# Normalisation of x and router rows moved to GpSimd, shared blocks added straight into X, in a four-layer attention and MoE kernel

## The chip, the cores and the metric

One core of one Trainium2 chip. The metric is the device time of one execution, in microseconds (us); the median of three runs is shown, and one execution was recorded by the hardware profiler. The engines are TensorE (PE), VectorE (DVE), ScalarE (ACT), GpSimd (POOL) and SyncE (SP, which here only issues DMAs).

## What is computed

A stream x of 16 sequences of 256 tokens of 128 numbers (f32) passes two layers. In layer 0 an ALiBi attention with a causal mask stands between two runs of a block that holds an attention over all keys (16 heads of 8) and a top-1 MoE; each adds half or all of itself to x. In layer 1 a top-2 MoE with shared experts stands on both sides of a banded attention. What matters here, cut from the reference:

```python
def _layernorm(x, g, b):
    mu = jnp.mean(x, axis=-1, keepdims=True)
    var = jnp.var(x, axis=-1, keepdims=True)
    return (x - mu) * jax.lax.rsqrt(var + EPS) * g + b
...
hn2 = _layernorm(x, ln2_g, ln2_b).reshape(-1, h)
logits = hn2 @ gate_w + gate_b
idx = jnp.argmax(logits, axis=-1)
mid = jax.nn.relu(jnp.einsum('th,ehf->etf', hn2, w1) + b1[:, None, :])
y = jnp.einsum('etf,efh->eth', mid, w2) + b2[:, None, :]
moe = y[idx, jnp.arange(hn2.shape[0])]
```

In layer 1 each token goes to its two best experts, weighted by their gates, and to eight shared experts, whose sum enters with 0.25 / 8.

## The kernel before

Nine phases follow one another, with a barrier between them: attention `full` (16 items of one sequence each); MoE; attention `causal` and then `full` (32 items); MoE; a route phase; MoE of layer 1; attention `band` (16 items); MoE of layer 1 with the 32 shared blocks ahead of the 71 routed ones; a final phase that adds the expert outputs to x and stores it.

**An attention phase** is written out by hand: `for i in bodies: for u in range(8)`, on each engine. Body i works on several items at once, each at another stage: x of item i+1 is combined (line 404 or 396) and its mean and variance taken (412, 417) in unit 4 on VectorE, and GpSimd takes the reciprocal roots (437 to 445; two in a row for `full`); item i is normalised in unit 0 on VectorE (454), turned and projected by TensorE in units 1 and 3; GpSimd "cuts" the f32 q and k into three bf16 parts (973, 974, 976), which SyncE stores and loads again as operands; item i-2 has its scores made by TensorE (1290) and their maximum taken by VectorE (1137, 1139), two heads a unit, over one pair of PSUM banks, so that the next scores wait for the maximum; at the next body's start `cast_max` turns the maxima to bf16 (1125, in `band` behind 1122) for TensorE to turn (1342); item i-3 and i-4 have the scores again (1308), their exponents on ScalarE (1003) and the values (1326); in unit 6 VectorE divides item i-4 (1178, 1180); item i-5 is added to x (1195, 1199, 1201) in unit 2, its router statistics are taken in unit 3 (503, 512), its roots on GpSimd (523, 527), and in unit 5 VectorE writes its normalised router rows (541).

**Routing.** Item i-6 is turned and multiplied with the router weights; VectorE picks the experts in units 2 to 4 (`choices`) and the slots in units 6 and 7 (`take_slots`, 654 to 684; in `band` with the gates, 669 to 681): the slot number is a sum of f32 numbers (672), which line 684 casts to int32. GpSimd then copies the token names into the rows (714) and scatters the rows with indirect DMAs (702; two an item in layer 0, four in layer 1). Each engine works in the order in which its program stands: what stands behind a waiting instruction waits too.

**The MoE phase** (`moe_phase`) takes blocks of 128 rows: SyncE loads one (1690), TensorE turns it and multiplies it with the expert's weights (1737, 1753), ScalarE and VectorE work between, VectorE copies the product out of PSUM (1652) and GpSimd scatters it to `outs` in DRAM (1705). Shared blocks take rows whose destinations were stored in DRAM during the first phase (8 DMAs of `shared_rows` on SyncE's queue).

**The final phase** loads for each of 16 items three tensors (two experts' outputs and the shared one, 1783) on ScalarE's queue, 5 items deep, adds them on VectorE (1796 four times, 1801), and SyncE stores x (1808).

Of the kernel before, what the change touches and what calls it, by code (L numbers as in the profile page):

```python
# [51 lines left out]
SHARED_PIECES = 8  # L52
# [212 lines left out]
def load_behind(nc, c, t, sp, i):  # L265
# [17 lines left out]
    if 6 <= i < 6 + SHARED_PIECES:  # L283
        rows = TOKENS // SHARED_PIECES
        at = (i - 6) * rows
        sp.dma_start(c.rows[SHARED + at:SHARED + at + rows, :], t["shared_rows"][at:at + rows, :]).then_inc(c.prefilled, 16)
# [62 lines left out]
class Front:  # L349
# [4 lines left out]
    def __init__(self, ph, c, terms, twice):  # L354
        self.c, self.terms, self.twice = c, terms, twice
# [30 lines left out]
    def combine(self, nc, dve, b, r):  # L386
# [12 lines left out]
        if self.terms > 1:  # L399
# [48 lines left out]
    def normalise(self, nc, dve, b):  # L448

        dve.wait_ge(self.rs_steps.sem, self.rs_steps.after(b, 7 if self.twice else None))  # L450
# [7 lines left out]
class Route:  # L458


    def __init__(self, ph, c, layer, deep=DEEP):
# [13 lines left out]
        self.place, self.slot = ph.sb("place", [P, 2, E]), ph.sb("slot", [P, 2, 2])  # L475
        self.placed, self.at_next = ph.sb("placed", [P, 2, 2, E]), ph.sb("at_next", [P, 2, E])
        self.over_sum, self.ex_next = ph.sb("over_sum", [P, 2]), ph.sb("ex_next", [P, 2])
        self.choice_parts, self.slot_parts = (7, 5) if layer else (3, 4)
# [9 lines left out]
        self.slots = ph.chain("slots", 7 if layer else 5)  # L488
# [41 lines left out]
    def normalise(self, nc, dve, b, r, src):  # L530
# [3 lines left out]
        dve.wait_ge(self.rs_steps.sem, self.rs_steps.after(b))  # L534

        if begun(b - 2):
            dve.wait_ge(*self.sent(b - 2))
            if self.layer:
                dve.wait_ge(self.shared_out.sem, self.shared_out.after(b - 2))
        for t in range(2):  # L540
            ins = nc.vector.tensor_scalar(self.rows[:, r, t, 0, 0:D], src(t), self.mv[:, t, 0:1], self.rs[:, 1, t:t + 1],
# [102 lines left out]
    def take_slots(self, nc, dve, b, r, bank, part):  # L644
# [21 lines left out]
        if part == 2:  # L666
# [4 lines left out]
            for k in range(self.k):  # L671
                ins = nc.vector.reduce_sum(self.slot[:, :, k], self.placed[:, k, :, :], AX)
# [10 lines left out]
        if part == self.slot_parts - 1:  # L683
            ch.step(nc.vector.tensor_copy(self.idx[:, r, :, 0:self.k], self.slot[:, :, 0:self.k]))
# [31 lines left out]
    def scatter_shared(self, nc, sp, b, r):  # L716
# [7 lines left out]
        if isinstance(b, int) and b == 0:  # L724
            sp.wait_ge(self.c.prefilled, 16 * (1 + SHARED_PIECES))
# [87 lines left out]
def attention_phase(nc, c, t, n, parts):  # L813
# [5 lines left out]
    with ExitStack() as ctx:  # L819
# [57 lines left out]
        bodies = range(-1, items + 6)  # L877
# [87 lines left out]
        def _(pool):  # L965
            def cut(g):
# [138 lines left out]
        def _(dve):  # L1105
            def x_of(g):
                s = g % SEQS
                return c.X[:, 2 * s:2 * s + 2, :]

            def stream(g, k):  # L1110

                return a1[:, k, :] if run_of(g).kind.full else x_of(g)[:, k, :]

# [28 lines left out]

            def normalise(g):

                if g >= 1:
                    dve.wait_ge(nT_done.sem, nT_done.after(g - 1))
                run_of(g).f.normalise(nc, dve, g % SEQS)
# [36 lines left out]
            def add_out(g):  # L1184
# [19 lines left out]
            def statistics(g):  # L1204

                run = run_of(g)
                dve.wait_ge(run.add_steps.sem, run.add_steps.after(g % SEQS))
                run.rt.statistics(nc, dve, g % SEQS, lambda k: stream(g, k))
# [20 lines left out]
            for i in bodies:  # L1229
                for u in range(8):  # L1230
# [4 lines left out]
                    if u == 0 and alive(i):  # L1235
                        normalise(i)
# [15 lines left out]
                    if u == 5 and routed(i - 5):  # L1252
                        routed(i - 5).normalise(nc, dve, (i - 5) % SEQS, (i - 5) % DEEP, lambda k: stream(i - 5, k))
                    if u == 6:
# [199 lines left out]
def route_phase(nc, c, t, n):  # L1454

    with ExitStack() as ctx:
        ph = Phase(nc, ctx, n, c.stale)
        f = Front(ph, c, 1, False)
# [117 lines left out]
def moe_phase(nc, c, t, n, layer, shared):  # L1576
# [8 lines left out]
    with ExitStack() as ctx:  # L1585
# [47 lines left out]
        def _(dve):  # L1633
            expert = {}
            for i in steps:
# [11 lines left out]
                if alive(i):  # L1647

                    dve.wait_ge(down_done.sem, down_done.after(i))
                    if i >= 4:  # L1650
                        dve.wait_ge(*moved(y_out, i - 4))
                    nc.vector.tensor_copy(y[:, i % 4, :], y_ps[i % 2]).then_inc(y_taken.sem, 1)  # L1652
# [31 lines left out]
        def _(sp):  # L1684
            def load(b):
                if b < shared:
                    at = SHARED + b * P
                else:
                    at = sp.value_load(c.table[0:1, 0, b - shared:b - shared + 1], min_val=0, max_val=SLOTS - P)
                sp.dma_start(x_in[:, b % TURN, :], c.rows[bass.ds(at, P), :]).then_inc(x_landed[b % TURN].sem, 16)  # L1690
# [253 lines left out]
```

## Time and profile before

| | before |
|---|---|
| median of 3 runs (lowest, highest) | 2230.12 us (2229.45, 2231.81) |
| profiled execution | 2230.55 us, span 2228.8 us |
| busy, share of the span | PE 1807.1 (81%), PEld 1349.5 (61%), DVE 1358.6 (61%), ACT 1066.9 (48%), POOL 845.8 (38%) |
| mean granted TensorE clock | 0.927 |

The span runs from the first to the last instruction. PEld is the loading of weights into TensorE, beside its matmuls. A busy share is a mean over phases whose limits differ, so it does not tell what ends last in any of them. Phases, by the first instructions of each: `full` from 15.9 us, MoE 358.7, `causal` and `full` 455.4, MoE 1062.3, route 1160.4, MoE 1296.1, `band` 1510.3, MoE 1890.1, final 2195.5.

### The profile page before, as it was taken

Reading aid. Unit: us, or ns where it says so; the run is one execution under the profiler, and the core shown is the slowest. Engines: PE = TensorE matmul, PEld = TensorE weight load, DVE = VectorE, ACT = ScalarE, POOL = GpSimd, SP = SyncE. Lnnn points to the kernel's source line nnn. Section 1 sums busy time; section 2 is a strip of 40 time slices with the busy share of each in tenths; the row PEclk is TensorE's granted clock in tenths of the full one; section 3 lists DMA queues with packets and bytes.
Section 4 is the critical chain, followed back from the end, with each engine's and each line's share of the span. In section 5 each row is a group of like instructions: output and inputs, shape, how many; then the busy total and the mean of one; then the engine's idle time right before and its main releaser. Section 6 shows DMA issues by size and latency. Waiting matters only on the chain. (4 is left out here: it accounts for less than half of the span.)

```text
span 2228.8 us, 52504 instructions
## 1 busy us (share of the span) xinstructions
PE 1807.1 (81%) x18974; PEld 1349.5 (61%) x19000; DVE 1358.6 (61%) x3967; ACT 1066.9 (48%) x1898; POOL 845.8 (38%) x1156
## 2 busy tenths in 40 slices
PE   2788785949999988875879979994988994999991
PEld 1344445925555544443878869991445542999991
DVE  4799963226666789985228834444688874234445
ACT  1677662415655677764336634441444442234440
POOL 4445523432222444542336723332244434333330
PEclk9899987969999999998889989995999996999996
DMA  5455411234444344330224211113444421111115
GB/s 136 105 152 139 125 51 50 59 89 101 107 105 104 93 104 107 95 94 22 58 66 114 87 50 50 49 43 101 98 118 112 114 81 51 42 49 50 49 48 158
DMA packets 221221, 190.96 MB, mean 86 GB/s; under 512 B 26129, under 2 KB 195217, under 8 KB 220826
## 3 DMA queue, kind: packets, MB, share of 16 engines
q1 hardware_dynamic: 193112, 150.69, 26.9%
q0 software_dynamic: 14208, 29.52, 4.0%
q10 hardware_dynamic: 13650, 7.41, 1.1%
q8 instruction: 158, 2.59, 0.5%
q14 instruction: 93, 0.76, 0.1%
HBM read 102.94 MB, written 88.88 MB: 86 GB/s over the span
## 5 line engine op out<-in xcount | busy, mean ns | idle before, releaser
L1003 ACT ACTIVATE prob<-ps 128x1024 f32<-128x1024 f32 (+2 forms) x512 | 454.4, 887 | 316.4 <-PE ps L1308 313.6
L1139 DVE TENSOR_REDUCE m<-ps 128x4 f32<-128x1024 f32 (+1 forms) x384 | 417.0, 1086 | 127.1 <-PE ps L1290 119.0
L1705 POOL DMA_INDIRECT outs<-y,x_in x252 | 241.8, 960 | 473.3 <-DVE y L1652 472.7
L1737 PE MATMUL ps<-xT,ws 128*128 128x128 f32 x2896 | 363.6, 277 | 4.1 <-ACT xT L1673 2.0
L1737 PEld LDWEIGHTS ps<-xT,ws 128*128 128x128 f32 x2896 | 351.6, 194 | 3.5 <-issue 1.1
L1639 DVE TENSOR_TENSOR hidT<-sg,ps 128x512 f32<-128x512 f32 x174 | 119.7, 688 | 296.1 <-ACT sg L1661 296.1
L1753 PE MATMUL ps<-w,hidT 128*128 (+1 forms) x2016 | 267.0, 276 | 1.2 <-DVE hidT L1639 1.2
L1290 PE MATMUL ps<-k,q 48*128 48x256 bf16 (+2 forms) x2304 | 192.5, 257 | 77.7 <-DVE m L1139 69.8
L1326 PE MATMUL ps<-prob,v 128*32 128x256 f32 (+4 forms) x4608 | 251.4, 338 | 0.3
L1753 PEld LDWEIGHTS ps<-w,hidT 128*128 128x128 f32 x2016 | 245.6, 192 | 1.7 <-issue 1.6
L1661 ACT ACTIVATE sg<-ps 128x512 f32<-128x512 f32 x174 | 103.9, 597 | 273.8 <-PE ps L1737 273.8
L1290 PEld LDWEIGHTS ps<-k,q 48*128 48x128 bf16 (+1 forms) x2304 | 67.8, 96 | 223.3 <-DVE m L1139 114.6
L1308 PE MATMUL ps<-q,k 55*128 55x256 bf16 (+2 forms) x2304 | 186.3, 249 | 13.1 <-DMA q<-mT 5.8
L1137 DVE TENSOR_REDUCE m<-ps 128x2 f32<-128x256 f32 (+1 forms) x256 | 130.7, 553 | 103.9 <-PE ps L1290 103.9
L1326 PEld LDWEIGHTS ps<-prob,v 128*32 128x32 f32 x4608 | 125.5, 111 | 63.7 <-issue 23.1
L1275 PE MATMUL ps<-mask,idb 128*128 128x320 bf16 x512 | 118.4, 314 | 38.4 <-DVE m L1139 31.3
L1652 DVE COPY y<-ps 128x128 f32<-128x128 f32 x252 | 72.3, 287 | 118.8 <-PE ps L1757 116.5
L1308 PEld LDWEIGHTS ps<-q,k 55*128 55x128 bf16 x2304 | 83.3, 95 | 96.8 <-issue 63.4
L1745 PE MATMUL ps<-idf,x_in 128*128 128x128 f32 x252 | 71.0, 282 | 60.6 <-DMA x_in<-rows 60.6
L1273 PE MATMUL ps<-mask,idb 128*128 128x256 bf16 x512 | 102.6, 283 | 20.3 <-DVE m L1137 15.0
L1646 DVE COPY ws<-w 128x512 f32 x220 | 92.0, 420 | 38.6 <-issue 28.4
L1666 ACT ACTIVATE hidT<-ps 128x512 f32<-128x512 f32 x78 | 46.6, 598 | 98.3 <-PE ps L1737 94.6
(300 smaller groups left out, 3032.6 us busy)
## 6 DMA issues: line engine op xcount, KB each, us to landing
parts<-part SPq DMA_DIRECT2D x128, 192.0 KB
q<-parts SPq DMA_DIRECT2D x128, 192.0 KB, 3.4
k<-parts SPq DMA_DIRECT2D x128, 192.0 KB, 4.3
x_in<-rows SPq DMA_DIRECT2D x252, 66.0 KB, 1.9
parts<-part SPq DMA_DIRECT2D x128, 128.0 KB
parts<-part SPq DMA_DIRECT2D x128, 64.0 KB
w<-in_w SPq DMA_DIRECT2D x16, 384.0 KB
A<-outs ACTq DMA_DIRECT2D x48, 128.0 KB, 3.3
```

Source lines behind the costliest of these rows:

```text
L1003: nc.scalar.activation(prob[:, unit % 4, :, 0:width], second_ps[:, :, 0:width], ACT.Exp, scale=SCALE).then_inc(exp_done.sem, 1)
L1137: ins = nc.vector.reduce_max(m[:, qt, :, u], first_ps[:, :, at:at + kind.keys[qt][1]], AX)
L1139: ins = nc.vector.reduce_max(m[:, :, :, u], first_ps[:, :, 0:kind.first_width].rearrange("p h (t k) -> p t h k", t=2), AX)
L1275: nc.tensor.matmul(ps[:, h, 0:kind.width], c.idb[:, :], c.mask[:, at:at + kind.width], start=True, stop=False)
L1290: ins = nc.tensor.matmul(first_ps[:, h, at:at + count], c.q[half, r, u, qt * P:(qt + 1) * P], c.k[half, r, u, lo:lo + count], start=kind.f ...
L1308: ins = nc.tensor.matmul(second_ps[:, h, at:at + count], c.k[half, r, u, kt * P:(kt + 1) * P], c.q[half, r, u, lo:lo + count], start=kind. ...
L1326: ins = nc.tensor.matmul(pv_ps[32 * h:32 * h + 32, to:to + count], c.v[:, g % VDEEP, kt, 4 * j + h, :], prob[:, (2 * j + h // 2) % 4, h % ...
L1639: nc.vector.tensor_tensor(hidT[:, (i + 1) % 2, :], sg[:, (i + 1) % 2, :], up_ps[(i + 1) % 2][1], ALU.mult).then_inc(hid_done.sem, 1)
L1661: ins = nc.scalar.activation(sg[:, (i + 1) % 2, :], up_ps[(i + 1) % 2][0], ACT.Silu)
L1705: nc.gpsimd.indirect_dma_start(out=c.outs[:, :], out_offset=bass.IndirectOffsetOnAxis(ap=x_in[:, i % TURN, D:D + 1].bitcast(I32), axis=0), ...
L1737: ins = nc.tensor.matmul(up[w][:, f * P:(f + 1) * P], weights[:, f * P:(f + 1) * P], xT[:, (i + 1) % 4, :], start=bool(layer), stop=bool(l ...
L1753: ins = nc.tensor.matmul(y_ps[i % 2], hidT[:, i % 2, f * P:(f + 1) * P], c.w[:, bass.ds(e * stride + (ups * FF + f * D), D)], start=f == 0 ...
```

## The change

- `Front.normalise` and `Route.normalise` issue on GpSimd, behind its own roots; waits that guard the buffers move with them, and VectorE's `combine`, `add_out` and `statistics` get waits on the normalisation before, whose inputs they overwrite.
- On GpSimd the x of item i+1 is normalised before the cut of item i (in bodies 0 and 1 behind it); the rows of item i-5 behind their roots. The scatter of item i-7 stands first in a body (before, that of item i-6 stood last). Router rows wait for the scatter three items back, not two; the name copy for three back, not one.
- `take_slots` parts 1 to 3 move from units 6 and 7 of a body to unit 1 of the next; the sum is written to the int32 tile directly, and the cast goes (in the route phase too). The phase gets one more body.
- Shared blocks: their product is added to `c.X` by VectorE, without `outs`, the indirect DMA or the destinations; `shared_rows` goes. The final phase loads two tensors an item, 8 deep.

The diff, cut to its core:

```diff
@@ Front.combine
+        if self.read_by_pool and b >= 1:
+            dve.wait_ge(self.n_ready.sem, self.n_ready.after(b - 1))
         for t in range(2):
             ins = nc.vector.bn_stats(...)
@@ Front.normalise
-    def normalise(self, nc, dve, b):
+    def normalise(self, nc, pool, b):
...
-            ins = nc.vector.tensor_scalar(out, self.c.X[:, 2 * b + t, :], self.mv[:, t, 0:1], rs, ALU.subtract, ALU.mult)
+            ins = nc.gpsimd.tensor_scalar(out, self.c.X[:, 2 * b + t, :], self.mv[:, t, 0:1], rs, ALU.subtract, ALU.mult)
@@ Route.normalise (on pool in place of dve)
+        if begun(b - self.deep):
+            pool.wait_ge(*self.sent(b - self.deep))
         if begun(b - 2):
-            dve.wait_ge(*self.sent(b - 2))
...
-            ins = nc.vector.tensor_scalar(self.rows[:, r, t, 0, 0:D], src(t), ...)
+            ins = nc.gpsimd.tensor_scalar(self.rows[:, r, t, 0, 0:D], src(t), ...)
@@ Route.take_slots
             for k in range(self.k):
-                ins = nc.vector.reduce_sum(self.slot[:, :, k], self.placed[:, k, :, :], AX)
+                with nc.allow_low_precision(reason="one whole number and zeros are added"):
+                    ins = nc.vector.reduce_sum(self.idx[:, r, :, k], self.placed[:, k, :, :], AX)
...
-            ch.step(nc.vector.tensor_copy(self.idx[:, r, :, 0:self.k], self.slot[:, :, 0:self.k]))
@@ attention_phase, gpsimd
+            def normalise(g):
+                run_of(g).f.rsqrt(nc, pool, g % SEQS)
+                if g >= 1:
+                    pool.wait_ge(nT_done.sem, nT_done.after(g - 1))
+                run_of(g).f.normalise(nc, pool, g % SEQS)
             for i in bodies:
+                if routed(i - 7):
+                    routed(i - 7).scatter(nc, pool, (i - 7) % SEQS, (i - 7) % DEEP)
                 if routed(i - 5):
                     routed(i - 5).rsqrt(nc, pool, (i - 5) % SEQS)
+                    routed(i - 5).normalise(nc, pool, (i - 5) % SEQS, (i - 5) % DEEP, lambda k: stream(i - 5, k))
                 if alive(i + 1) and i not in (0, 1):
-                    run_of(i + 1).f.rsqrt(nc, pool, (i + 1) % SEQS)
+                    normalise(i + 1)
                 if alive(i):
                     cut(i)
                 if i in (0, 1):
-                    run_of(i + 1).f.rsqrt(nc, pool, (i + 1) % SEQS)
+                    normalise(i + 1)
                 if routed(i - 6):
-                    routed(i - 6).name_rows(nc, pool, (i - 6) % SEQS, (i - 6) % DEEP, 1)
-                    routed(i - 6).scatter(nc, pool, (i - 6) % SEQS, (i - 6) % DEEP)
+                    routed(i - 6).name_rows(nc, pool, (i - 6) % SEQS, (i - 6) % DEEP, DEEP)
@@ attention_phase, vector: add_out and statistics
+                    if s >= 1:
+                        dve.wait_ge(run.rt.rows_ready.sem, run.rt.rows_ready.after(s - 1))
@@ attention_phase, vector: the units
-                    if u == 0 and alive(i):
-                        normalise(i)
+                    if u == 1:
+                        take_slots(i - 7, 1, 2, 3)
...
-                    if u == 5 and routed(i - 5):
-                        routed(i - 5).normalise(nc, dve, ...)
                     if u == 6:
                         take_slots(i - 6, 0)
                         if alive(i - 4):
                             divide_out(i - 4)
-                        take_slots(i - 6, 1)
-                    if u == 7:
-                        take_slots(i - 6, 2, 3, 4)
@@ moe_phase, vector (and SyncE's and GpSimd's loops begin their part at block `shared`)
+                if 0 <= i < shared:
+                    dve.wait_ge(down_done.sem, down_done.after(i))
+                    nc.vector.scalar_tensor_tensor(c.X[:, i, :], y_ps[i % 2], 0.25 / E, c.X[:, i, :], ALU.mult,
+                                                   ALU.add).then_inc(y_taken.sem, 1)
@@ final_phase
-    deep = 5
+    deep = 8
-                for k in range(3):
+                for k in range(2):
...
-                added.step(nc.vector.scalar_tensor_tensor(x, y[:, r, 2, :, :], 0.25 / EXPERTS, x, ALU.mult, ALU.add))
```

## Rows read from the trace of the kernel before

**Rows 1.** Windows: us; busy PE PEld DVE ACT POOL; clock; DMA share; GB/s

```profile
194.22:211.33 17.11, 13.63 (x170) 8.30 (x173) 16.06 (x38) 12.31 (x18) 9.15 (x16) 1.00 0.50 134
560.00:576.00 16.00, 15.75 (x212) 9.26 (x212) 10.32 (x27) 9.75 (x16) 4.35 (x5) 1.00 0.38 97
1890.00:2195.00 305.00, 290.85 (x2575) 290.06 (x2575) 116.01 (x277) 117.70 (x278) 98.61 (x103) 0.97 0.17 47
2195.00:2228.00 33.00, 0.00 (x0) 0.00 (x0) 25.60 (x80) 0.00 (x0) 0.00 (x0) 0.50 0.87 254
```

**Rows 2.** Timeline, VectorE, routed full body: start, us, engine, line, tiles

```profile
206.08 1.23 DVE L1139 TENSOR_REDUCE m<-ps 128x4 f32<-128x1024 f32 x1
...
208.22 0.59 DVE L664 TENSOR_TENSOR placed_0a<-place_0a,best_0a 128x16 f32<-128x16 f32 x1
208.73 1.21 DVE L1139 TENSOR_REDUCE m<-ps 128x4 f32<-128x1024 f32 x1
...
210.05 1.09 DVE L684 CAST s_idx_0a<-slot_0a 128x2 int32<-128x2 f32 x1
...
211.33 1.23 DVE L1139 TENSOR_REDUCE m<-ps 128x4 f32<-128x1024 f32 x1
```

**Rows 3.** Timeline of GpSimd in the same body

```profile
204.55 0.22 POOL L437 TENSOR_SCALAR rs_0a<-mv_0a 128x2 f32<-128x2 f32 x1 [0.75 <-DVE mv_0a L417]
...
207.62 1.16 POOL L973 TENSOR_TENSOR rest<-qk,part 128x512 f32<-128x512 f32 x1
208.74 1.15 POOL L974 TENSOR_TENSOR part<-qk,part 128x512 bf16<-128x512 f32 x1
209.97 1.15 POOL L976 TENSOR_TENSOR part<-rest,part 128x512 bf16<-128x512 f32 x1
```

**Rows 4.** Timeline of VectorE and GpSimd in a late full body

```profile
273.87 2.22 DVE L541 TENSOR_SCALAR rows_0a<-a,r_mv_0a,r_rs_0a 128x128 f32<-128x128 f32 x2
...
274.85 1.16 POOL L976 TENSOR_TENSOR part<-rest,part 128x512 bf16<-128x512 f32 x1
...
276.01 1.21 DVE L1139 TENSOR_REDUCE m<-ps 128x4 f32<-128x1024 f32 x1
...
278.22 1.22 DVE L1139 TENSOR_REDUCE m<-ps 128x4 f32<-128x1024 f32 x1
...
280.02 1.23 DVE L1139 TENSOR_REDUCE m<-ps 128x4 f32<-128x1024 f32 x1 [0.22 <-PE ps L1290]
```

**Rows 5.** Timeline of VectorE, a routed band body

```profile
1683.35 0.82 DVE L1139 TENSOR_REDUCE m<-ps 128x4 f32<-128x640 f32 x1 [0.28 <-PE ps L1290]
...
1685.50 1.06 DVE L664 TENSOR_TENSOR placed_6a<-place_6a,best_6a 128x16 f32<-128x16 f32 x1
...
1686.57 0.81 DVE L1139 TENSOR_REDUCE m<-ps 128x4 f32<-128x640 f32 x1
...
1688.35 0.37 DVE L1122 TENSOR_SCALAR m<-m,bc 128x16 f32<-128x16 f32 x2
...
1689.04 0.83 DVE L1139 TENSOR_REDUCE m<-ps 128x4 f32<-128x640 f32 x1
...
1693.04 0.82 DVE L1139 TENSOR_REDUCE m<-ps 128x4 f32<-128x640 f32 x1 [1.55 <-PE ps L1290]
```

**Rows 6.** Timeline of GpSimd in the same band body

```profile
1685.38 1.16 POOL L976 TENSOR_TENSOR part<-rest,part 128x512 bf16<-128x512 f32 x1
```

**Rows 7.** Timeline of VectorE and TensorE in a causal body

```profile
566.56 0.18 DVE L1125 CAST mb<-m 128x32 bf16<-128x32 f32 x1
...
567.86 0.22 PE L1342 MATMUL ps<-idb,mb 128*16 128x128 bf16 x1
```

**Rows 8.** Line 684, route phase: min/median/max ns, first and last start

```profile
L684 DVE CAST s_idx<-slot x16: 160/161/170, 1180.2 to 1282.5; 128x4 int32<-128x4 f32 x16
```

**Rows 9.** Timeline of VectorE in the final phase

```profile
2198.66 1.26 DVE L1796 SCALAR_TENSOR_TENSOR X<-A,gates,X 128x128 f32<-128x128 f32 x4 [14.70 <-DMA A<-outs]
2199.96 0.42 DVE L1801 SCALAR_TENSOR_TENSOR X<-A,X 128x256 f32<-128x256 f32 x1
```

More of the change, by code:

```diff
@@ L51 @@
 W0_PIECE = EXPERTS * W0 // SEQS
-SHARED_PIECES = 8
 W1_PIECE = EXPERTS * W1 // SEQS
@@ L349, with __init__ @@
 class Front:
-    def __init__(self, ph, c, terms, twice):
-        self.c, self.terms, self.twice = c, terms, twice
+    def __init__(self, ph, c, terms, twice, read_by_pool=True):
+        self.c, self.terms, self.twice, self.read_by_pool = c, terms, twice, read_by_pool
         if terms > 1:
@@ L446, in rsqrt @@
         ch.end()
-    def normalise(self, nc, dve, b):
-        dve.wait_ge(self.rs_steps.sem, self.rs_steps.after(b, 7 if self.twice else None))
+    def normalise(self, nc, pool, b):
+        pool.wait_ge(self.rs_steps.sem, self.rs_steps.after(b, 7 if self.twice else None))
         for t in range(2):
@@ L528, in rsqrt, with normalise @@
         ch.end()
-    def normalise(self, nc, dve, b, r, src):
+    def normalise(self, nc, pool, b, r, src):
         if not live(b):
             return
-        dve.wait_ge(self.rs_steps.sem, self.rs_steps.after(b))
+        pool.wait_ge(self.rs_steps.sem, self.rs_steps.after(b))
+        if begun(b - self.deep):
+            pool.wait_ge(*self.sent(b - self.deep))
         if begun(b - 2):
-            dve.wait_ge(*self.sent(b - 2))
             if self.layer:
-                dve.wait_ge(self.shared_out.sem, self.shared_out.after(b - 2))
+                pool.wait_ge(self.shared_out.sem, self.shared_out.after(b - 2))
         for t in range(2):
-            ins = nc.vector.tensor_scalar(self.rows[:, r, t, 0, 0:D], src(t), self.mv[:, t, 0:1], self.rs[:, 1, t:t + 1],
+            ins = nc.gpsimd.tensor_scalar(self.rows[:, r, t, 0, 0:D], src(t), self.mv[:, t, 0:1], self.rs[:, 1, t:t + 1],
                                           ALU.subtract, ALU.mult)
@@ L875, in alive, with x_of, stream @@
             return 0 <= g < items
-        bodies = range(-1, items + 6)
+        def x_of(g):
+            s = g % SEQS
+            return c.X[:, 2 * s:2 * s + 2, :]
+        def stream(g, k):
+            return a1[:, k, :] if run_of(g).kind.full else x_of(g)[:, k, :]
+        bodies = range(-1, items + 7)
         @block.sync
@@ L1105, in _ @@
         def _(dve):
[L1106 to L1112, printed above, removed]
             def cast_max(g):
@@ L1141, in first_maximum @@
                 ins.then_inc(first_max.sem, 1)
[L1143 to L1147, printed above, removed]
             def take_v(g):
@@ L1207, in statistics @@
                 dve.wait_ge(run.add_steps.sem, run.add_steps.after(g % SEQS))
+                if g % SEQS >= 1:
+                    dve.wait_ge(run.rt.rows_ready.sem, run.rt.rows_ready.after(g % SEQS - 1))
                 run.rt.statistics(nc, dve, g % SEQS, lambda k: stream(g, k))
@@ L1686, in load @@
                 if b < shared:
-                    at = SHARED + b * P
+                    sp.dma_start(x_in[:, b % TURN, 0:D], c.rows[SHARED + b * P:SHARED + (b + 1) * P, 0:D]).then_inc(
+                        x_landed[b % TURN].sem, 16)
                 else:
                     at = sp.value_load(c.table[0:1, 0, b - shared:b - shared + 1], min_val=0, max_val=SLOTS - P)
-                sp.dma_start(x_in[:, b % TURN, :], c.rows[bass.ds(at, P), :]).then_inc(x_landed[b % TURN].sem, 16)
-            sp.wait_ge(c.prefilled, 16 * (1 + SHARED_PIECES))
+                    sp.dma_start(x_in[:, b % TURN, :], c.rows[bass.ds(at, P), :]).then_inc(x_landed[b % TURN].sem, 16)
+            sp.wait_ge(c.prefilled, 16)
             for i in range(-5, blocks):
@@ L1697, in _ @@
                         sp.wait_ge(x_turned.sem, x_turned.after(i - 3))
-                        sp.wait_ge(*moved(y_out, i - 3))
+                    if i - 3 >= shared:
+                        sp.wait_ge(*moved(y_out, i - 3 - shared))
                     load(i + 5)
@@ L1702, in _ @@
         def _(pool):
-            for i in range(blocks):
+            for i in range(shared, blocks):
                 pool.wait_ge(y_taken.sem, y_taken.after(i))
@@ L1707, in _ @@
                     out_offset=bass.IndirectOffsetOnAxis(ap=x_in[:, i % TURN, D:D + 1].bitcast(I32), axis=0),
-                    in_=y[:, i % 4, :], in_offset=None).then_inc(y_out[i % 4].sem, 16)
-            for b in range(blocks - 4, blocks):
+                    in_=y[:, (i - shared) % 4, :], in_offset=None).then_inc(y_out[(i - shared) % 4].sem, 16)
+            for b in range(blocks - shared - 4, blocks - shared):
                 pool.wait_ge(*moved(y_out, b))
@@ L1762, in final_phase @@
 def final_phase(nc, c, t, n):
-    deep = 5
+    deep = 8
     with ExitStack() as ctx:
         ph = Phase(nc, ctx, n, c.stale)
-        y = c.A[:, 0:6 * deep, :].rearrange("p (r k t) d -> p r k t d", r=deep, k=3)
-        landed = [ph.count(f"landed{r}", 16 * 3) for r in range(deep)]
-        added = ph.chain("added", 3)
+        y = c.A[:, 0:4 * deep, :].rearrange("p (r k t) d -> p r k t d", r=deep, k=2)
+        landed = [ph.count(f"landed{r}", 16 * 2) for r in range(deep)]
+        added = ph.chain("added", 2)
         stored = ph.count("stored", 16)
@@ L1798, in _ @@
                     added.step(ins)
-                    dve.wait_ge(added.sem, added.so_far(b))
-                x = c.X[:, 2 * b:2 * b + 2, :]
-                added.step(nc.vector.scalar_tensor_tensor(x, y[:, r, 2, :, :], 0.25 / EXPERTS, x, ALU.mult, ALU.add))
+                    if k == 0:
+                        dve.wait_ge(added.sem, added.so_far(b))
                 added.end()
```

27 lines of the change are left out of this document (9 added, 18 removed).

## The prediction

> **What bounds the kernel now.** I read the busy time by stage first, then the timelines of one repeating body of each kind. In the attentions each body runs eight units; in a unit TensorE makes the scores of two heads, VectorE takes their maximum (line 1139, or 1137), and TensorE may write the next scores only behind it. In a routed full body, 17.11 us, VectorE is busy for 16.06 us, TensorE for 13.63, ScalarE for 12.31, GpSimd for 9.15 [rows 1]: VectorE sets the pace. In a causal body TensorE is busy for 15.75 of 16 us and VectorE for 10.32 [rows 1]: TensorE sets it. In the last MoE phase TensorE has 290.85 of 305 us [rows 1]. In the final phase VectorE works item after item, 25.6 of 33 us, with the DMA engines at 0.87 [rows 1].
>
> The timeline shows why VectorE is so full. In the seventh unit of a full body line 664, on 16 elements, takes 0.59 us, and in the eighth the cast of line 684, on 2 elements, takes 1.09 [rows 2]; both end at a boundary between GpSimd's three "cut" instructions: 208.81 beside 208.74, and 211.14 beside 211.12 [rows 3]. In the band body line 664 takes 1.06 us, to 1686.56, and GpSimd's third cut ends at 1686.54 [rows 5, 6]. So a small VectorE operation from SBUF waits until GpSimd's running instruction has ended, while the maxima, which read PSUM, pass. A late body gives the price: there the cut ended at 276.01, before these units. Its seventh unit takes 2.21 us (276.01 to 278.22) and its eighth 1.80 [rows 4], the same operations as in the steady body, which has 2.65 (206.08 to 208.73) and 2.60 [rows 2]. The collision costs 1.24 us a body. In that late body the two normalisations of line 541 took 2.22 us together beside the cut [rows 4]; by the four additions of the same size in 1.26 us [rows 9] such a pair costs about 0.6.
>
> **The change part by part.** Sums are made against the profiled execution, 2230.55 us (span 2228.8); the median of the runs is 2230.12.
>
> 1. *x normalised by GpSimd (line 454 off VectorE).* In a body the pair stands inside a unit whose length the loop of maximum and scores sets, so taking it out gains nothing by itself: VectorE's 0.6 us are hidden already. What counts is GpSimd's price for it, since its cut comes behind. No such operation is in the trace. Below it cannot be cheaper than the TENSOR_SCALAR on 2 elements, 0.22 us [rows 3]; above stands TENSOR_TENSOR on 512 elements, 1.16 us [rows 3]. With 128 elements it is nearer to the lower: 0.22 plus a quarter of the difference of 0.94 is 0.45, less a little for one tensor input in place of two: I take 0.40, so 0.8 us for a pair. The cut starts 0.8 us later.
>
> 2. *Router rows by GpSimd (line 541 off).* Again 0.8 us, in front of the next x roots, which GpSimd now starts after waiting 0.75 us for VectorE [rows 3]: hidden in the full body. In the band body it runs beside the four two-input additions of line 404; 0.2 us lost there (0 to 0.8, one or two held instructions). In the late full bodies the collision of line 541 goes: 2.22 less 0.6 is 1.6, and the unit it stands in (273.87 less 1.14, to 276.01) keeps about 1.9 of its 3.28 us. 1.35 us in each of the two phases with such a body: 2.7 us.
>
> 3. *Slots moved to the second unit of the next body, written as whole numbers, no cast.* Lines 664, 672 and their followers leave the units in which GpSimd cuts. In their new unit VectorE idles 1.55 us in the band body [rows 5] and GpSimd is past its cut. So the 1.24 us come back, unless cast_max (line 1125, 0.18 us in rows 7) or line 1122, the first SBUF operations left at the end of the eighth unit, are held in their place. Full body: without line 664's wait the eighth maximum starts at 208.22, ends by 209.4; the cut's first instruction, 207.62 plus 0.8, runs from 208.42 to 209.58. The cast waits 0.2 us, in the shadow of the next scores. If the pair costs under 0.75 us, the second instruction has begun and holds the cast to about 210.6; 0.85 us of the 1.24 are lost, 0.4 is left. That is a knife edge, and I take 0.85 us a body. There are 9 such bodies in each of the two full attentions: 18 x 0.85 = 15.3 us.
>    Band body: unit seven falls from 3.22 us to 2.15 (1683.35 to where line 664 began, 1685.50). Line 1122 then arrives at 1686.24 (after the maximum that ran 0.74 us), and the third cut, 0.8 us later than 1685.38, holds it until 1687.34; the next maximum follows 0.69 us behind it, as now (1688.35 to 1689.04), at 1688.03 in place of 1689.04 [rows 5, 6]. That is 1.0, less 0.2 of part 2: 0.8 us in 9 bodies, 7.2 us. Without the hold it would be 1.9. Two late band bodies, past their cut, gain 0.7 each from an eighth unit of 2.47: 1.4 us.
>    Causal bodies: the cast stands at 566.56 and TensorE takes its result at 567.86 [rows 7]; a hold of up to 1.1 us fits in these 1.3 us. Nothing.
>    Route phase: the cast goes there too, but it stood in the wait between two dependent small operations. 16 of 0.16 us [rows 8] bound it at 2.6; I take 0.
>
> 4. *Waits added.* combine and statistics on VectorE, add_out too, wait for GpSimd's normalisation of the item before, which ends most of a body earlier; behind them stand the maxima. Nothing, while GpSimd has its 7.96 idle us a body [rows 1]; four operations of 0.4 take 1.6 of these. The scatter now heads GpSimd's queue of the next body and waits there for the second unit; behind it stand the router roots, whose moments come only in the fourth. At the end of a phase the name copy no longer waits for the scatter before: 0.5 us in the last attention (0 to 2).
>
> 5. *Shared blocks.* 32 copies become additions into X, their 32 indirect DMAs, and 8 preparatory DMAs in the first phase, go. TensorE bounds the MoE phase [rows 1]; 0 (a range of 1 either way).
>
> 6. *Final phase.* Each of 16 items loses the third addition, 0.42 us [rows 9]: 6.7 us, and the first addition waits for two transfers in place of three, 0.4. The DMA engines, at 0.87, move three quarters of the bytes in about three quarters of the time, so they follow at best; I take off 0.8: 6.3 us (4 to 8).
>
> Sum: 15.3 + 2.7 + 7.2 + 1.4 + 0.5 + 6.3 = 33.4. 2230.55 - 33.4 = 2197.
>
> On the collision the Trainium skill agrees with what the timelines show: its GPSIMD Engine Reference (Key points) says that GpSimd shares its SBUF interfaces with VectorE and collides with VectorE instructions that use two ports or take two SBUF inputs. Its VectorE: DVE Perf Modes (Mode 2x_2P) counts f32 copies from SBUF among the two-port ones, which speaks against the change: cast_max, such a copy, would inherit the wait. That makes the first rival below more likely than the rows alone would.
>
> **Rivals.**
> - *The wait only moves.* cast_max is held in every full body (0.4 left: 7.2 us), the band gains 0.3 (2.7), the rest as above (2.7 + 0.5 + 6.3): 19, 2211. For it: a delayed cut and an eighth unit that begins earlier meet at exactly this instruction. Against: at a pair of 0.8 they just miss.
> - *Nothing is held.* 18 x 1.24 + 9 x 1.9 + 2.7 + 1.4 + 0.5 + 6.3 = 50: 2180. For it, the late body's 2.21 and 1.80 [rows 4]; against, the cut lies across the end of the body in the full and band phases.
> - *GpSimd becomes the bound: slower.* Decisive is the price of one normalisation. GpSimd's idle 7.96 us hold four of 2.0 us; from there on the body lengthens by what is over. At 2.5 us: 9.15 + 10 + about 1 of gaps = 20.2 in place of 17.1, 18 times: 55 us, less the 9 of the final phase and tails: 2276. For it: nothing in the trace shows GpSimd with per-partition scalars on a wide tile. Against: 2.0 us would be nearly twice its 512-element operation.
>
> **How the numbers follow.** My forecast has 0.52, the moved wait 0.22, nothing held 0.14, GpSimd as bound 0.08, and 0.04 is left for a gain eaten by something I don't see. The forecast's own range is 2188 to 2205. The range of 8 in 10 takes in both rivals on the fast side: 2176 to 2218. What a measurement can tell from no change is 0.2%, 4.5 us. Faster by more holds all but the last two cases: 0.87; within it 0.04; slower 0.09.
>
> **What would show it.** Right: full bodies of about 16.2 us, band bodies of about 18.7, causal ones unchanged at 16.5; GpSimd's normalisation at 0.3 to 0.5 us; final phase some 6 us shorter; lines 664 and 672 at 0.17 us. Cast_max at 0.17 us in the full bodies speaks for the forecast, at 0.5 to 1.2 for the moved wait. Wrong: normalisations over 1.2 us, a maximum that waits for GpSimd's normalisation, or TensorE waiting for line 1369's input in steady bodies.

## The result, and the profile after

| | before, beside it | after |
|---|---|---|
| median (lowest, highest) | 2230.97 us (2229.45, 2233.75) | 2273.59 us (2264.92, 2279.31) |
| profiled execution's span | 2228.8 us | 2272.4 us |
| busy: PE, DVE, ACT, POOL | 1807.1, 1358.6, 1066.9, 845.8 | 1828.9, 1287.3, 1068.6, 995.6 |
| mean granted TensorE clock | 0.927 | 0.912 |

The ratio is 1.0186 (95% interval 1.0152 to 1.0221): 1.9% slower. The forecast was 1.5% faster, and its whole range, to 2218 us, lies below the result.

The span by phase shows where the time went. A phase begins with its first DMA, so each length comes from two rows of a timeline; the load phase, the four MoE phases and the route phase stand together in the last column.

| us | `full` | `causal`, `full` | `band` | final | all other |
|---|---|---|---|---|---|
| before | 342.8 | 606.8 | 379.8 | 33.4 | 866.0 |
| after | 368.4 | 641.7 | 373.2 | 24.9 | 864.2 |
| difference | +25.6 | +34.9 | -6.6 | -8.5 | -1.8 |
| forecast | -9.0 | -9.0 | -9.1 | -6.3 | 0 |

The band and the final phase gained, 15.1 us together where 15.4 were forecast. The two stages with full bodies lost 60.5 us. Here is one of their bodies again, first in windows (us; busy PE PEld DVE ACT POOL; clock; DMA share; GB/s), of after:

```profile
194.22:213.28 19.06, 14.91 (x165) 8.75 (x165) 14.12 (x33) 12.04 (x19) 12.27 (x21) 0.91 0.42 105
```

The stretch is about one period, from just behind the end of one cut to the end of the next. Beside the 17.11 us of before [rows 1], VectorE works 1.94 us less, GpSimd 3.1 more, and no engine is busy for more than 15 of 19 us. So none of them is a bound: they wait for one another.

The timeline of VectorE in a full body of after (start, us, engine, line, tiles, [idle before it and what ended it]):

```profile
207.15 1.23 DVE L1144 TENSOR_REDUCE m<-ps 128x4 f32<-128x1024 f32 x1 [0.77 <-PE ps L1288]
...
209.29 1.21 DVE L1144 TENSOR_REDUCE m<-ps 128x4 f32<-128x1024 f32 x1
210.54 0.43 DVE L1130 CAST mb<-m 128x32 bf16<-128x32 f32 x1
211.08 1.23 DVE L1144 TENSOR_REDUCE m<-ps 128x4 f32<-128x1024 f32 x1
...
213.94 0.17 DVE L662 TENSOR_TENSOR placed_0a<-place_0a,best_0a 128x16 f32<-128x16 f32 x1
...
217.54 1.22 DVE L1144 TENSOR_REDUCE m<-ps 128x4 f32<-128x1024 f32 x1
...
220.93 1.23 DVE L1144 TENSOR_REDUCE m<-ps 128x4 f32<-128x1024 f32 x1 [1.20 <-PE ps L1288]
```

The two units that the forecast shortened are shorter: the seventh takes 2.14 us (207.15 to 209.29) and the eighth 1.79, against 2.65 and 2.60 [rows 2], and line 662 takes 0.17 us. But from 217.54 to 220.93 a unit takes 3.39 us that took 2.10 before. TensorE's timeline shows what it waits for:

```profile
218.66 0.39 PE L1306 MATMUL ps<-q,k 55*128 55x256 bf16 x4 [2.17 <-DMA q<-mT]
```

The second pass of scores (line 1306) subtracts each row's maximum as one more row of q, and SyncE brings that row by DMA (`q<-mT`, 8 KB). GpSimd and SyncE in the same body of after:

```profile
205.06 0.23 POOL L434 TENSOR_SCALAR rs_0a<-mv_0a 128x2 f32<-128x2 f32 x1 [1.84 <-DVE mv_0a L414]
...
208.21 1.59 POOL L451 TENSOR_SCALAR A<-X,mv_0a,rs_0a 128x128 f32<-128x128 f32 x2
...
212.12 1.16 POOL L987 TENSOR_TENSOR part<-rest,part 128x512 bf16<-128x512 f32 x1
...
213.31 3.02 SPq L908 DMA_DIRECT2D parts<-part  x6
216.37 0.51 SPq L945 DMA_DIRECT2D q<-mT  x1
```

and in before:

```profile
211.15 3.31 SPq L904 DMA_DIRECT2D parts<-part  x6
214.50 0.54 SPq L941 DMA_DIRECT2D q<-mT  x1
...
216.65 0.12 PEld L1308 LDWEIGHTS ps<-q,k 55*128 55x128 bf16 x4 [0.35 <-DMA q<-mT]
216.66 0.39 PE L1308 MATMUL ps<-q,k 55*128 55x256 bf16 x4
```

`q<-mT` needs nothing of GpSimd. It stands behind the six stores of the cut's parts in SyncE's program, and these wait for the cut's end. Count from the first maximum of the body (211.33 in before, 211.08 in after). The stores start at -0.18 in before and at +2.23 in after, `q<-mT` is issued at +3.17 and at +5.29, 2.12 us later, and TensorE waits 2.17. The two agree because there was no slack: in before the matmuls run 2.16 us behind the issue, and the loading of their weights had already waited 0.35 us for this DMA; in after they run 2.29 us behind it. The list of longest waits (who waited for what; total us, times, longest) has it over the whole kernel, with SyncE's own wait for the cut. Before:

```profile
PE ps L1308 <- DMA q<-mT: 5.8, 7, 1.8
...
SPq L904 <- POOL part L976: 492.3, 62, 13.4
```

After:

```profile
PE ps L1306 <- DMA q<-mT: 55.8, 25, 3.9
...
SPq L908 <- POOL part L987: 620.7, 62, 15.9
```

In after 9.1 us more for `q<-mT` stand at line 1271.

A stall can have a second price, the clock. Windows of after across a later one, in which TensorE waits 2.79 us for `q<-mT`, to 236.97 (columns as above):

```profile
234.00:237.00 3.00, 0.21 (x6) 0.04 (x4) 2.90 (x11) 0.00 (x0) 0.82 (x1) 1.00 0.83 242
237.00:240.00 3.00, 3.00 (x20) 2.15 (x20) 0.47 (x4) 2.25 (x4) 2.31 (x4) 0.71 1.00 208
240.00:243.00 3.00, 2.82 (x31) 1.21 (x28) 2.43 (x6) 2.49 (x4) 1.19 (x4) 0.72 0.24 55
243.00:246.00 3.00, 2.90 (x45) 1.84 (x43) 2.27 (x5) 1.61 (x2) 2.64 (x8) 1.00 0.02 5
```

After 3 us in which TensorE was busy for 0.21, the granted clock is 0.71 and 0.72 in the next two windows, a mixture of the 2.4 and the 1.2 GHz level: from 239 to 241 it reads 0.50, which is 1.2 GHz. Then it is 1.00 again. Not every stall does this: behind the one of 2.17 us above, the clock reads 1.00 in each microsecond from 218 to 224.

The final phase in after, VectorE:

```profile
2250.26 3.70 DVE L1801 SCALAR_TENSOR_TENSOR X<-A,gates,X 128x128 f32<-128x128 f32 x12 [11.60 <-DMA A<-outs]
```

Only the additions of line 1801 are left (1796 in before), four an item at 0.31 us, as they were [rows 9]; the 0.42 us of the fifth is gone, and the first starts 11.60 us, not 14.70, after VectorE's last work (2.73 us behind the phase's first DMA, not 3.21).

### The profile page after: what moved, and what is told of

The parts are those of the page before. It is cut to its first block and busy times, and to the rows that moved or that the text cites. A ratio compares the mean times of both kernels' runs of the same rounds, so it can differ in the third digit from the quotient of the medians.

```text
span 2272.4 us, 52361 instructions
## 1 busy us (share of the span) xinstructions
PE 1828.9 (80%) x18974; PEld 1358.8 (60%) x19000; DVE 1287.3 (57%) x3663; ACT 1068.6 (47%) x1898; POOL 995.6 (44%) x1348
## 5 line engine op out<-in xcount | busy, mean ns | idle before, releaser
L1710 POOL DMA_INDIRECT outs<-y,x_in x220 | 210.9, 959 | 506.6 <-DVE y L1655 506.0
L1655 DVE COPY y<-ps 128x128 f32<-128x128 f32 x220 | 63.0, 286 | 119.3 <-PE ps L1762 117.0
L1271 PE MATMUL ps<-mask,idb 128*128 128x256 bf16 x512 | 103.2, 285 | 26.3 <-DVE m L1142 14.4
L700 POOL DMA_INDIRECT rows<-rows_6a,s_idx_6a x64 | 64.1, 1002 | 75.5 <-DVE gates L680 60.1
```

The costliest lines, as they stand in the source:

```text
L1710: nc.gpsimd.indirect_dma_start(out=c.outs[:, :], out_offset=bass.IndirectOffsetOnAxis(ap=x_in[:, i % TURN, D:D + 1].bitcast(I32), axis=0), ...
```

## The experiments

My theory, once the two traces stood side by side: a loop of its own sets the full body's length. VectorE takes the statistics of the next x in unit 4; GpSimd works on roots (3.1 us), the normalisation (1.6) and the cut (3.5); SyncE issues six stores (3.0), then `q<-mT`, which lands 2.3 us on; TensorE makes unit 3's scores, and behind these come unit 4's maximum and the statistics again, and then the next roots (205.06 to 222.92 in the body above, 17.86 us). Rivals: GpSimd's longer cut holds VectorE's operations on SBUF; TensorE gets x late; the new waits on VectorE cost.

**1. Only the order in SyncE's queue.** The kernel after with `q<-mT` issued ahead of the stores, and the same edit on the kernel before.

```diff
+                if alive(i - 3):
+                    sp.wait_ge(mT_taken.sem, mT_taken.after(i - 3))
+                    sp.dma_start(c.q[MAX_ROW:..., (i - 3) % DEEP, :, :], mT[:, :]).then_inc(max_in.sem, 16)
                 if alive(i - 1):
                     store_parts(i - 1)
-                if alive(i - 3):
-                    ... (the same three lines)
```

> The changed kernel with one move: SyncE issues the small transfer of the negated maxima (q<-mT) before it waits for GpSimd's cut and stores the parts, not behind. Theory Q (the transfer stands in SyncE's queue behind stores that wait for the cut, and the cut now ends about 2.2 us later): TensorE's waits on q<-mT (55.8 us) go almost wholly, the fourth unit of the full bodies falls from 3.4-6.3 us to 2.1, those bodies from 17.5-20 us to about 16, total about 2200. Theory P (GpSimd's normalisations hold VectorE and the operands come late, whatever SyncE's order): full bodies stay at 18-19 us, total 2265 to 2280. Theory D (the transfer itself is slow among the other DMA traffic): issue to landing stays long and the total falls by less than 20 us.

Measured: 2200.06 us, ratio to before 0.987 (0.9848 to 0.9892).

> The kernel before with the same single move of the q<-mT transfer. Theory Q: before, the transfer landed some 2 us ahead of its use, so nothing was to be had: 2226 to 2232. Theory D: the same. Theory P has no opinion; a gain of over 10 us would say that the order cost something before too (the few steady bodies of 18 to 20 us in it).

Measured: 2233.49 us, 1.0008 (0.9988 to 1.0028), no change, as expected, though 1.5 us above the range named.

Three lines moved in one queue turn 1.9% slower into 1.3% faster, and do nothing for the kernel before. No wait of TensorE for `q<-mT` is left among the longest waits of the edited kernel. VectorE there, in a full body:

```profile
206.20 1.23 DVE L1144 TENSOR_REDUCE m<-ps 128x4 f32<-128x1024 f32 x1 [0.50 <-PE ps L1288]
...
208.35 1.22 DVE L1144 TENSOR_REDUCE m<-ps 128x4 f32<-128x1024 f32 x1
209.60 0.18 DVE L1130 CAST mb<-m 128x32 bf16<-128x32 f32 x1
210.14 1.23 DVE L1144 TENSOR_REDUCE m<-ps 128x4 f32<-128x1024 f32 x1 [0.36 <-PE ps L1288]
```

Units seven and eight take 2.15 and 1.79 us, and five bodies from 202.72 to 284.67 mean 16.39 us, where 16.2 was forecast. The span, 2198.0 us, is 74.4 below after's. Windows of the whole first attention, after and then this kernel, show how that splits (columns as above):

```profile
15.90:384.60 368.70, 251.56 (x2656) 145.96 (x2656) 233.67 (x527) 199.33 (x289) 197.95 (x320) 0.86 0.39 95
```

```profile
15.90:353.50 337.60, 237.20 (x2656) 139.71 (x2656) 234.75 (x527) 199.66 (x289) 198.46 (x320) 0.93 0.42 104
```

Of the 31.1 us between them, 14.4 is the same 2656 matmuls running at a clock of 0.86 in place of 0.93; the other 16.7 is time in which TensorE runs no matmul.

**2. One part of the change at a time.** The x normalisation back on VectorE in unit 0 (router rows stay on GpSimd); then both back, so that moved slots, no cast and shared blocks remain; then these two with `q<-mT` first; and the shared blocks alone in the kernel before. The expectations stand in this order: x back; both back; both back with `q<-mT` first; x back with `q<-mT` first; shared blocks alone.

```diff
 # x back
-            ins = nc.gpsimd.tensor_scalar(out, self.c.X[:, 2 * b + t, :], ...)
+            ins = nc.vector.tensor_scalar(out, self.c.X[:, 2 * b + t, :], ...)
...
+                    if u == 0 and alive(i):
+                        normalise(i)
 # router rows back as well, and with them VectorE's new waits away
-                    routed(i - 5).normalise(nc, pool, ...)
+                    if u == 5 and routed(i - 5):
+                        routed(i - 5).normalise(nc, dve, ...)
```

> The changed kernel with x of the attentions normalised by VectorE again, in unit 0 as before; router rows stay on GpSimd, slots moved, shared blocks added straight. Theory Q: GpSimd's 1.59 us in front of the cut go; the row pair stands where GpSimd waited anyway, so the cut comes about as early as before and the transfer is in time: full bodies 16.0 to 16.8 us, total about 2205. Theory P: half of GpSimd's normalisations stay, so about half of the loss stays: 2235 to 2255.

> The changed kernel with both normalisations on VectorE again; only the moved slots without the cast, the late scatter and the shared blocks are left of the change. Theory Q: as with x alone on VectorE, within 10 us, as the row pair is hidden on GpSimd and nearly so on VectorE: about 2205. Theory P: all of the loss is gone: 2190 to 2200, clearly faster than with the rows on GpSimd. If the moved slots were harmful themselves it would be above 2231.

> Both normalisations on VectorE (as in e5_all_dve: moved slots without the cast, shared blocks straight into X) and the q<-mT transfer ahead of the stores. e5_all_dve still had 16.7 us of TensorE waits on that transfer, in bodies of 16.0 to 16.6 us and in one of 19.4. Theory Q (queue): these go, total 2168 to 2178. Theory R, a rival for what is left: GpSimd's normalisations cost nothing of themselves once the transfer is early, so this equals the changed kernel with the move (2200); it would be refuted by anything under 2190.

> e3_x_on_dve (x on VectorE, router rows on GpSimd) with the q<-mT transfer ahead of the stores. e3_x_on_dve still had 21.4 us of waits on it. Theory Q: 2175 to 2185, within 8 us of e6_all_dve_mt_first (2177), since the row pair on GpSimd stands where GpSimd waited. If it stays at 2195, the rows on GpSimd cost 20 us of their own.

> The kernel before with the shared-block part alone (product added into X, no destinations, final phase with two tensors an item, 8 deep). Both theories: the final phase falls by 6 to 8 us, the MoE phases stay: ratio 0.996 to 0.998, about 6 us under before.

| GpSimd normalises | `q<-mT` behind the stores | `q<-mT` first |
|---|---|---|
| x and rows | 2273.59 (after) | 2200.06, 0.987 |
| rows | 2197.05, 0.9845 (0.9821 to 0.9868) | 2179.31, 0.976 (0.9734 to 0.9786) |
| neither | 2185.26, 0.9794 (0.9772 to 0.9816) | 2176.87, 0.9733 (0.9704 to 0.9762) |
| neither, shared blocks alone | 2218.14, 0.9921 (0.9891 to 0.995) | |

The kernels ran in groups, each beside the kernel before (2230.97 us beside after; 2232.69, 2232.12 and 2233.05 us in the others), so differences across groups carry one or two microseconds more. Read down the right column: with the queue out of the way, router rows on GpSimd cost 2.4 us, less than these runs can tell apart, and x on GpSimd another 20.8; down the left column, with the queue as it was, the rows cost 11.8 and x 76.5. Read across: the queue's order costs 8.4, 17.7 and 73.5 us as GpSimd gets more to do ahead of the cut. Even with nothing on GpSimd TensorE waits:

```profile
PE ps L1306 <- DMA q<-mT: 16.7, 23, 2.3
```

The moved slots alone shorten the body and so bring the need for `q<-mT` forward. Three kernels came out faster than expected: x back (2197 us for about 2205), both back (2185, under the figures of both theories) and the shared blocks alone (14.0 us gained for about 6). Moving the slots was the part that paid (32.9 us between the last two rows of the left column, with the cast and the late scatter); both normalisations on GpSimd lose. The fastest kernel of the study has both on VectorE and `q<-mT` first: 2.7% faster than before.

Where the 20.8 us go, the phases show: with `q<-mT` first, x on GpSimd makes the first attention longer by 4.4 us (333.0 to 337.4), the second by 3.5 (595.6 to 599.1) and the band by 12.0 (360.9 to 372.9). The eighth unit of a band body of after, VectorE and GpSimd:

```profile
1708.78 0.81 DVE L1144 TENSOR_REDUCE m<-ps 128x4 f32<-128x640 f32 x1
1709.11 1.16 POOL L985 TENSOR_TENSOR part<-qk,part 128x512 bf16<-128x512 f32 x1
1709.63 0.81 DVE L1127 TENSOR_SCALAR m<-m,bc 128x16 f32<-128x16 f32 x2
1710.35 1.15 POOL L987 TENSOR_TENSOR part<-rest,part 128x512 bf16<-128x512 f32 x1
1710.47 1.07 DVE L1130 CAST mb<-m 128x32 bf16<-128x32 f32 x1
1711.64 0.82 DVE L1144 TENSOR_REDUCE m<-ps 128x4 f32<-128x640 f32 x1
```

and of the fastest kernel:

```profile
1657.70 1.16 POOL L982 TENSOR_TENSOR part<-rest,part 128x512 bf16<-128x512 f32 x1
1657.84 0.81 DVE L1138 TENSOR_REDUCE m<-ps 128x4 f32<-128x640 f32 x1
1658.69 0.37 DVE L1121 TENSOR_SCALAR m<-m,bc 128x16 f32<-128x16 f32 x2
1659.09 0.18 DVE L1124 CAST mb<-m 128x32 bf16<-128x32 f32 x1
1659.52 0.83 DVE L1138 TENSOR_REDUCE m<-ps 128x4 f32<-128x640 f32 x1 [0.24 <-PE ps L1288]
```

The later cut holds line 1127 (0.81 us for the pair in place of 0.37) and then `cast_max` (1.07 in place of 0.18), one behind each of two GpSimd instructions: the unit takes 2.86 us against 1.68. It does the same in the two kernels compared here (2.87 with x on GpSimd, 1.68 without), but their whole bodies differ by only 0.79 us, 18.97 against 18.18, since unit 0 without the normalisation has become shorter. Eight such bodies are 6.3 of the band's 12.0; 5.4 more stand in its first bodies, which I did not take apart.

**3. Lateness alone.** In the two kernels with both normalisations on VectorE, two GpSimd subtractions on scratch data (128x512, 2.15 us) ahead of each cut; nothing else changes in the loop. They occupy GpSimd as a normalisation does, so what they show is the price of GpSimd's time ahead of the cut, without GpSimd's result.

```diff
+                for k in range(2):
+                    nc.gpsimd.tensor_tensor(filler[:, 1, :], filler[:, 0, :], filler[:, 0, :], ALU.subtract)...
                 split.begin()
```

> e5_all_dve with two GpSimd subtractions of 128x512 f32 on scratch data put in front of each cut (about 2.4 us), nothing else: no value of the computation passes through them. Theory Q: the delay of the cut alone reproduces the loss: TensorE waits on q<-mT in nearly every full body, these bodies grow by about 2 us to 17.5 to 19.5, total 2230 to 2255. Theory P (what costs is the normalised data itself coming from GpSimd): only what VectorE's small operations are held more, under 15 us: 2187 to 2200.

Measured: 2290.91 us, 1.0245 (1.0204 to 1.0286), 105.7 us over the kernel without them.

> The same two scratch subtractions, with the q<-mT transfer issued ahead of the stores. Theory Q: the delay costs little now, what it shifts of GpSimd's holds on VectorE's small operations: at most 20 us over e6_all_dve_mt_first, so 2170 to 2195, and no waits on q<-mT. Theory P or any in which the late cut hurts through late operands: as slow as e8_all_dve_delay.

Measured: 2233.96 us, 0.9998 (0.9981 to 1.0015), 57.1 over.

A later cut, with GpSimd's normalisation absent, brings the whole loss and more (the delay is 2.15 us, the pair's was 1.55). The first expectation was too small, and the second one wrong: with the queue mended I expected the delay to be hidden, and it cost 57 us. The trace of the second kernel shows a part of it:

```profile
203.30 1.16 POOL L986 TENSOR_TENSOR part<-qk,part 128x512 bf16<-128x512 f32 x1
203.48 2.30 DVE L449 TENSOR_SCALAR A<-X,mv_0a,rs_0a 128x128 f32<-128x128 f32 x2
...
204.54 1.16 POOL L988 TENSOR_TENSOR part<-rest,part 128x512 bf16<-128x512 f32 x1
...
205.70 1.21 DVE L1146 TENSOR_REDUCE m<-ps 128x4 f32<-128x1024 f32 x1
```

The cut now lies across unit 0, where VectorE normalises x: 2.30 us for the pair that takes 0.59 in the fastest kernel, and the unit takes 3.36 us in place of 1.72; the full body takes 17.29 us against 15.97. So a late cut has two prices: one through SyncE's queue (57 us between the two kernels of this pair) and one that this order leaves in place (57 us here). VectorE's held operations are what the trace shows of the second; by an estimate, 18 full bodies of 1.32 us are 24 us of it, and the rest was not taken apart.

**4. The cut ahead of x.** GpSimd takes the roots, cuts item i and normalises x of item i+1 behind; once with `q<-mT` behind the stores, once first.

```diff
                 if alive(i + 1) and i not in (0, 1):
-                    normalise(i + 1)
+                    roots(i + 1)
                 if alive(i):
                     cut(i)
+                if alive(i + 1):
+                    normalise(i + 1)
```

> The changed kernel with GpSimd's order turned: roots of x, then the cut, then the normalisation of x (before: roots, normalisation, cut). SyncE's order as changed. GpSimd does the same work. Theory Q (the late cut is what costs, by the q<-mT transfer behind the stores): the cut ends 1.6 us earlier, most waits on the transfer go, total 2200 to 2220. If GpSimd's work as such were the cost, it stays above 2250. A new risk: the normalised x comes late for TensorE's turn, then waits there appear instead.

Measured: 2204.88 us, 0.9873 (0.9846 to 0.9899).

> Both moves on the changed kernel: cut ahead of x's normalisation, transfer ahead of the stores. If what e1_mt_first (2200) has left over e6_all_dve_mt_first (2177) is the delayed cut that holds lines 1122 and 1125 of VectorE (eighth unit of the band body 2.87 us against 1.68), this gives back most of it: 2178 to 2190. If it is GpSimd's own 0.80 us operations that hold VectorE, or x comes late, it stays at 2195 to 2205.

Measured: 2203.58 us, 0.9866 (0.9835 to 0.9896).

The order alone takes 69 us off after, which again puts the loss on the cut's lateness. But the queue's order now gives nothing, because what is late is x. With the stores first TensorE waits 19.6 us for `q<-mT` and 43.4 for x, with `q<-mT` first nothing and 55.0: the wait moves. Longest waits of the second kernel, then its GpSimd and TensorE (the timeline's columns):

```profile
PE ps L1372 <- POOL A L451: 55.0, 24, 21.6
```

```profile
199.55 1.60 POOL L451 TENSOR_SCALAR A<-X,mv_0a,rs_0a 128x128 f32<-128x128 f32 x2
201.21 0.44 PE L1372 MATMUL ps<-idf,A 128*128 128x128 f32 x2 [0.85 <-POOL A L451]
```

In experiment 1 the same wait came 3 times, at the starts of phases, and 37.4 us in all; here it comes 24 times, and the 17.6 us more stand in later bodies. The body takes 17.07 us. GpSimd can be late with the cut or with x; on this schedule neither order fits the normalisation in.

**5. The price by itself.** The kernel before, with ten GpSimd operations on scratch data in the load phase.

> The kernel before with ten GpSimd operations on scratch data in the load phase, each behind the one before: tensor_scalar with two per-partition scalars, with one, with two constants, with one constant, and tensor_tensor, at 128x128 and 128x512 f32. The changed kernel's took 0.80 us at 128 elements. If the per-partition scalars are what costs, the forms with constants take 0.3 to 0.5 us at 128 and the forms with one scalar lie between; if the second operation costs, the two-constant form is as slow as the two-scalar form; if all TENSOR_SCALAR are slow by the element, all four take about 0.8 and some 2.5 us at 512, with tensor_tensor at 0.43 and 1.16.

One run, 2235.12 us. GpSimd's timeline; line 235 is the form of the normalisation (two scalars per partition), 237 one such scalar, 239 two constants, 241 one constant, 243 two tensors:

```profile
9.25 1.12 POOL L235 TENSOR_SCALAR prices<-prices 128x128 f32<-128x128 f32 x1
...
12.53 0.40 POOL L243 TENSOR_TENSOR prices<-prices 128x128 f32<-128x128 f32 x1
13.04 2.08 POOL L235 TENSOR_SCALAR prices<-prices 128x512 f32<-128x512 f32 x1
15.22 1.58 POOL L237 TENSOR_SCALAR prices<-prices 128x512 f32<-128x512 f32 x1
16.89 1.93 POOL L239 TENSOR_SCALAR prices<-prices 128x512 f32<-128x512 f32 x1
18.91 1.50 POOL L241 TENSOR_SCALAR prices<-prices 128x512 f32<-128x512 f32 x1
20.49 1.04 POOL L243 TENSOR_TENSOR prices<-prices 128x512 f32<-128x512 f32 x1
```

TENSOR_SCALAR is dearer than TENSOR_TENSOR at the same size, though it reads one tensor less. The second operation adds 0.50 us on 512 elements with scalars per partition and 0.43 with constants, while a scalar per partition in place of a constant adds 0.08 to one operation. (The first operation here, 1.12 us, is above the 0.80 of the same form in the attentions.)

## Why the prediction was wrong

**The step that failed: part 1's "The cut starts 0.8 us later", with no cost but VectorE's held operations, and part 4's "Nothing" for what stands behind the moved work.** I followed the later cut to VectorE alone. Behind it on SyncE stand six stores and, in the same program, a DMA that TensorE needs in every body; what each queue holds behind the delayed instruction was the question that part 4 put to VectorE and GpSimd and not to SyncE. The trace of before held the answer: a wait of 492.3 us by SyncE for the cut, and matmuls 2.16 us behind the issue of `q<-mT`, which is its landing time. Experiment 1 prices the omission at 73.5 us, the forecast's whole error (76.6) but 3. That the mended kernel, at 2200, comes so near to 2197 is in part luck: its two stages with full bodies gained 4.8 us less than forecast and its band 2.2 less, its final phase and the other phases 4.5 more. None of the three signs of being wrong that the forecast named came up in a steady body of after; they name no DMA.

**The lateness itself was mis-sized twice.** Against the body's first maximum the stores start 2.41 us later. 1.55 of it is the pair of normalisations, forecast at 0.8. Another 0.76 is the gain itself: the roots start at -6.78 in before (204.55 to 211.33) and at -6.02 in after (205.06 to 211.08), since the units between have become shorter while GpSimd's chain has not. A shorter body takes slack from every chain that runs beside it; the experiment with neither normalisation on GpSimd, which still waits 16.7 us for `q<-mT`, shows it. By an estimate from these rows (2.12 less 0.75) the issue would have come about 1.4 us late on a slack of nothing even at the forecast's price, so the better price alone would not have saved the forecast.

**Part 1's price.** 0.80 us for one, 1.59 for the pair, twice the 0.40 I took between the bounds 0.22 and 1.16. I leaned to the lower bound, on the argument that one tensor input must be cheaper than two; experiment 5 shows the opposite. And x on GpSimd was not free even with the queue mended: 20.8 us.

**Part 2.** Right, once the queue is mended: router rows on GpSimd cost 2.4 us, inside the error. With the queue as it was they cost 11.8.

**Part 3.** Right for the full body: 2.14 and 1.79 us for the units, 0.17 for the slots, 16.39 us a body in experiment 1. In the band VectorE was held, but twice, at line 1127 and at `cast_max`, where one hold was forecast: a body fell from 19.45 us to 18.95, not to 18.7, and the phase gave 6.6 us for a forecast of 9.1. With both normalisations on VectorE neither is held there, and the band is 18.5 us shorter than before. `cast_max` in the full bodies lies between forecast and moved wait: from 205 us on it takes 0.43, 0.62, 0.18, 0.62 and 0.66 us in after, and 0.18, 0.18, 0.98, 0.31 and 0.18 in experiment 1. The Trainium skill's VectorE: DVE Perf Modes (Mode 2x_2P) counts such a copy, f32 out of SBUF, among those that use both ports, which made me weigh the moved wait. The band agrees: there this copy takes 1.07 us beside a GpSimd instruction that ends with it, and 0.18 without one.

**Parts 5 and 6.** The final phase gave 8.5 us for 6.3, outside by 0.5 of the bounds 4 to 8. The shared blocks alone gave 14 us, of which 8.0 in the final phase; of the other 6, on one profile each, 2.3 lie in the band and 2.8 in the last MoE phase, and I did not settle why.

**The rivals.** GpSimd as the bound came out at 2276, and the result is 2273.6, but its mechanism is refuted: the price is 0.80 us, not over 2.0, GpSimd is busy for 12.27 of 19.06 us, and one move in SyncE's program, which takes nothing from GpSimd, gives it back. It was the right time for a wrong reason. "The wait only moves" and "nothing is held" were both about VectorE and missed the queue as well.

**Open.** Bodies of after differ, 17.59 us and 19.60 for the two from 205.15 on, and in experiment 1 between 15.77 and 17.31; why was not studied. That `q<-mT` on another engine's queue would do the same as its place ahead of the stores was not tried.

## What to carry to other kernels

Before you delay an instruction, list what each DMA-issuing queue holds behind the transfer that waits for it, and read from the trace how long before its use each of these lands: a small transfer that needs nothing of the delayed work can be the one that stalls TensorE. A change that shortens a loop spends the slack of every chain beside it, so sum the chains again with the new length. Order a queue by when things are ready, not by item.

## What the runs showed of the hardware

- GpSimd's TENSOR_SCALAR with two scalars per partition takes 0.80 us on 128x128 f32 in the attentions and 2.08 on 128x512; TENSOR_TENSOR takes 0.40 and 1.04 (experiment 5). VectorE's same normalisation takes 0.34.
- Two VectorE operations on SBUF in a row can be held behind two GpSimd instructions in a row: 2.30 us for a pair that takes 0.59 alone.
- A stall of TensorE can cost more than its length: behind 3 us with 0.21 us of matmuls the granted clock was 0.71 and 0.72 in the next two windows of 3 us (behind a stall of 2.17 us it stayed at 1.00), and over the first attention the matmuls' busy time rose from 237.20 to 251.56 us.
